# The order of additions, ReLU and hi/lo halves in the batch stage of a rule-and-tower recommendation kernel

### What is the reference?

```python
t = tanh(relu(x_not @ Wn1 + bn1) @ Wn2 + bn2)
iv = field_vectors.at[:, not_idx, :].set(t)

def pair_fuse(pairs, W1, b1, W2, b2):
    v = concatenate([iv[:, pairs[:, 0]], iv[:, pairs[:, 1]]], axis=-1)
    return relu(v @ W1 + b1) @ W2 + b2
...
z = (and_out.sum(axis=1) + or_out.sum(axis=1) + einsum('bfh,f->bh', iv, remaining)) / count
h = concatenate([z, dense_ctx], axis=1)
h = maximum(h @ W_top1 + b_top1, 0.0)
h = maximum(h @ W_top2 + b_top2, 0.0)
y = h @ W_top3
```

### What does the change do?

Three things change in the batch stage. ScalarE writes the `x_hi` halves of a tile ahead of the ReLU of the AND tile that follows. VectorE writes the `x_lo` halves of a tile ahead of the additions of the tile that follows. In an AND tile the pair that is looked up first (slot 2*tile) is also added first, and its sum is the one that ScalarE takes the ReLU of; the result still goes to that slot.

```diff
--- before.py
+++ after.py
@@ -557,9 +557,9 @@
                         act.activation(x_hi[:, cb, 4 * h:4 * h + 4, tile * P:(tile + 1) * P],
                                        bank[4 + h][:].rearrange("p (b c) -> p b c", b=4), func).then_inc(turned_hi, 1)
 
-                def relu_second(c, tile):
-
-                    slot = (2 * tile + 1) % 4
+                def relu_first(c, tile):
+
+                    slot = (2 * tile) % 4
                     act.wait_ge(added, 4 * c + tile + 1)
                     act.activation(looked[:, slot, 0, :], looked[:, slot, 0, :], ACT.Relu).then_inc(relued, 1)
 
@@ -588,10 +588,10 @@
 
                 def turn_out(c, source, tile):
 
+                    turn_hi(c, source, tile)
                     following = turn_after(c, source, tile)
                     if exists(*following) and following[1] == AND:
-                        relu_second(following[0], following[2])
-                    turn_hi(c, source, tile)
+                        relu_first(following[0], following[2])
 
                 for tile in range(TILES):
                     if tile % 2 == 0:
@@ -740,7 +740,7 @@
                         slots = [tile]
                         use = c * 4 + source
                     else:
-                        slots = [(2 * tile + 1) % 4, (2 * tile) % 4]
+                        slots = [(2 * tile) % 4, (2 * tile + 1) % 4]
                         use = c * 4 + 2 + tile // 2
                     for n, slot in enumerate(slots):
                         dve.wait_ge(looked_up[slot], 32 * (use + 1))
@@ -754,7 +754,8 @@
                             op.then_inc(first_added, 1)
                             dve.wait_ge(first_added, 4 * c + tile + 1)
                             dve.wait_ge(relued, 4 * c + tile + 1)
-                            dve.scalar_tensor_tensor(out=a, in0=a, scalar=0.0, in1=looked[:, slots[0], 0, :],
+                            first = looked[:, slots[0], 0, :]
+                            dve.scalar_tensor_tensor(out=first, in0=a, scalar=0.0, in1=first,
                                                      op0=ALU.max, op1=ALU.add).then_inc(and_summed, 1)
 
                 def turn_lo(c, source, tile):
@@ -774,10 +775,10 @@
                 add_rows(0, REMAINING, 0)
                 def turn_out(c, source, tile):
 
+                    turn_lo(c, source, tile)
                     following = turn_after(c, source, tile)
                     if exists(*following):
                         add_rows(*following)
-                    turn_lo(c, source, tile)
 
                 add_rows(0, REMAINING, 1)
                 for tile in range(TILES):
```

### What does the profiler show before the change?

How to read it: one execution, slowest core, us unless ns; L and a number is a source line. 1 busy time by engine, 2 the same in 40 slices (tenths; PEclk the granted TensorE clock), 3 DMA queues, 4 the chain that set the end, 5 groups by cost and what they waited for, 6 DMA issues and landing times.

```text
span 1559.9 us, 16328 instructions
## 1 busy us (share of the span) xinstructions
PE 1526.6 (98%) x6764; PEld 1229.7 (79%) x6764; DVE 467.4 (30%) x443; ACT 273.0 (17%) x405; POOL 174.2 (11%) x146
## 2 busy tenths in 40 slices
PE   6999999999999999999999999999999899999998
PEld 5888888888887777777777777777887777787775
DVE  4311122111122231142222331101345544435350
ACT  3111131111221131131111221111112221222121
POOL 0000000000000000000000023200004434435330
PEclk9999999999999999999999999999999999999999
DMA  7422144222243253263222352423216656647440
GB/s 286 159 100 77 69 136 169 104 101 98 76 176 99 72 199 107 73 220 99 99 99 72 109 210 98 131 96 100 94 70 212 202 185 192 203 147 245 137 161 2
DMA packets 72666, 206.09 MB, mean 132 GB/s; under 512 B 6536, under 2 KB 27144, under 8 KB 71584
## 3 DMA queue, kind: packets, MB, share of 16 engines
q1 hardware_dynamic: 16760, 86.86, 16.0%
q0 software_dynamic: 18432, 67.12, 13.5%
q10 hardware_dynamic: 37416, 51.32, 10.0%
HBM read 155.09 MB, written 50.18 MB: 132 GB/s over the span
## 4 chain that ended last, share of the span: by engine, by line
PE 94%; DMA 2%; DVE 2%; POOL 1%; issue 1%; ACT 0%; SPq 0%; POOLq 0%; ACTq 0%; DVEq 0%
PE bank L809 30%; PE bank L811 30%; PE bank L810 30%; PE bank L893 3%; DMA stage<-half,ids_now 2%; PE bank L928 1%; POOL stage L423 1%; DVE stage L748 1%; PE bank L938 0%; DMA stage<-x_pieces_in 0%; DMA stage<-w_blocks_in 0%; DVE stage L757 0%; PE bank L867 0%; PE bank L909 0%; DVE x_lo L771 0%
## 5 line engine op out<-in xcount | busy, mean ns | idle before, releaser
L809 PE MATMUL bank<-x_hi,w_hi 128*128 128x500 f32 (+2 forms) x904 | 356.3, 394 | 13.1 <-DVE w_lo L333 13.1
L809 PE MATMUL bank<-w_hi,x_hi 128*125 128x512 f32 x928 | 365.6, 394 | 0.3 <-DVE w_lo L333 0.3
L810 PE MATMUL bank<-w_lo,x_hi 128*125 128x512 f32 x928 | 365.2, 394 | 0.0
L811 PE MATMUL bank<-w_hi,x_lo 128*125 128x512 f32 x928 | 365.1, 393 | 0.0
L811 PE MATMUL bank<-x_hi,w_lo 128*128 128x500 f32 (+2 forms) x904 | 352.9, 390 | 0.0
L810 PE MATMUL bank<-x_lo,w_hi 128*128 128x500 f32 (+2 forms) x904 | 352.7, 390 | 0.0
L635 DVE CAST x_hi<-stage 128x2000 fp32r<-128x2000 f32 (+1 forms) x57 | 69.3, 1217 | 501.0 <-PE bank L811 482.2
L809 PEld LDWEIGHTS bank<-x_hi,w_hi 128*128 128x128 f32 x904 | 172.6, 191 | 47.3 <-issue 13.6
L809 PEld LDWEIGHTS bank<-w_hi,x_hi 128*125 128x125 f32 x928 | 171.7, 185 | 44.4 <-issue 0.7
L811 PEld LDWEIGHTS bank<-w_hi,x_lo 128*125 128x125 f32 x928 | 171.7, 185 | 43.9
L810 PEld LDWEIGHTS bank<-w_lo,x_hi 128*125 128x125 f32 x928 | 172.2, 186 | 42.9
(11 more groups left out here) (63 smaller groups left out, 864.5 us busy)
## 6 DMA issues: line engine op xcount, KB each, us to landing
stage<-x_pieces_in SPq DMA_DIRECT2D x29, 1000.0 KB, 5.5
half<-small ACTq DMA_DIRECT2D x116, 250.0 KB
stage<-w_blocks_in SPq DMA_DIRECT2D x52, 512.0 KB, 4.3
hidden_t<-small ACTq DMA_DIRECT2D x40, 250.0 KB
stage<-hidden_t SPq DMA_DIRECT2D x10, 1000.0 KB, 5.2
tanh_t<-small ACTq DMA_DIRECT2D x40, 250.0 KB
stage<-tanh_t SPq DMA_DIRECT2D x10, 1000.0 KB, 4.8
stage<-fold_pieces_in SPq DMA_DIRECT2D x8, 1024.0 KB, 4.8
```

Of the source, the lines that this page charges most:

```text
L809: pe.matmul(out, s_hi, m_hi, start=start, stop=False)
L810: pe.matmul(out, s_hi, m_lo, start=False, stop=False)
L811: return pe.matmul(out, s_lo, m_hi, start=False, stop=stop)
```

### How fast was the old version?

| | |
|---|---|
| time, median of 3 runs | 1554.71 us (1547.64 to 1557.87) |
| span of the profiled execution | 1559.9 us |
| that execution, TensorE busy | 1526.6 us, 98% |
| VectorE busy | 467.4 us, 30% |
| ScalarE busy | 273.0 us, 17% |
| GpSimd busy | 174.2 us, 11% |
| share of TensorE in the chain that ended last | 94% |

### What was expected?

The prediction took TensorE to bound the batch stage. It summed 7.2 us of chain and 1.5 us of clock to 8.7 us, so 1554.7 - 8.7 = 1546.0 us, with a range of 1539 to 1556 us.

### Faster or slower?

Change in run time: -0.7%.

The changed kernel took 1541.8 us (median of 10 runs, 1538.22 to 1547.07) against 1553.54 us for the kernel before (10 runs, 1544.69 to 1560.16). The ratio is 0.993 with a 95% interval of 0.9906 to 0.9953, so between 7.3 and 14.6 us were gained.

What follows compares the result with a forecast made beforehand.

Steps and rivals of the forecast that it cites:

- The place: Batch stage: TensorE is the limit and stands still chiefly once per chunk, at the third AND tile's transposes.
- The size of the wait: Third AND tile: TensorE's transposes waited 13.8 us for x_lo over four chunks, about 3.5 us in each.
- The chain taken out: Behind the third AND tile's last landing, 1.19 + 0.61 = 1.8 us leave the chain per chunk, 7.2 us in four.
- The clock: Stretches with the first three stalls: a shorter stall may give back some granted clock, at most 6.5 us, counted 1.5 us.
- The first and second AND tile: Their additions, now behind the halves of the tile before, are ready barely in time, at no cost and no gain.
- The sum: Whole kernel: 8.7 us gained, 1554.7 us to 1546.0 us; within 1% had chance 0.87.

### Why was the prediction right, and where it was too small?

The kernel became faster by 0.7%, 1541.8 us against 1553.5 us. **The main cause:** in each chunk TensorE waited for VectorE before it could transpose the third AND tile, 3.93, 2.58, 2.50 and 2.34 us in the profile before, 1.80, 0, 0 and 0 us after; and the lower TensorE clock that followed three of the four stalls (5.9 us in that execution) went with them. That this is the cause and not only goes along with it is shown by a run of the changed kernel with two more VectorE operations behind the sum of that tile, which leave its values as they are: TensorE waited there 3.85, 1.77, 2.79 and 2.19 us again, three of the four waits were followed by the lower clock, and the kernel took 1554.26 us, a ratio of 1.0001 (0.9978 to 1.0023) to the kernel before.

- **The place.** It was said that TensorE is the limit and stands still chiefly at one tile of each chunk, whose rows can be looked up only after the first AND tile was transposed. That held: between the profiled executions 10.5 us were gained between the first and third AND tile's transposes, 5.9 us right behind the third, and nothing elsewhere.
- **The size of the wait, 3.5 us a chunk.** The 13.8 us that TensorE's transposes waited for `x_lo` were read as four stalls of 3.5 us. They were six waits: two of 1.23 us stand at the first tiles of the batch stage, in both kernels, and the four at the third AND tile are 11.35 us, 3.93 us in the first chunk and 2.34 to 2.58 us in the others. The 7.2 us do not rest on this reading, but the clock term does.
- **The chain taken out, 1.8 us a chunk.** One addition (1.19 us) and `x_lo` of the tile before (0.61 us) were to leave the chain behind the last landing. They did: behind the landing stand one addition and the sum, 2.5 us (two of 1.23 us) in place of 4.2 us (2.38 + 1.22 + 0.61). As the whole gain at that place the term was too small: 7.2 us in four chunks were predicted and 10.5 us measured (9.6 us of it TensorE's idle time). What it left out is that the landing itself came 1.1 to 1.2 us earlier in the second to fourth chunk (11.5 to 11.7 us after the start of the first AND tile's transposes in place of 12.6 to 12.9), and 0.3 us in the first. Of this, 0.6 us are GpSimd's second lookup for the tile, which in the second chunk lasted 1.34 us in place of 1.96 us, as VectorE's additions fell differently beside it. With the order of the halves alone the landing came at 11.7 to 12.0 us; with the order of pairs alone at 11.1 to 11.7 us in those chunks, the lookup taking 0.99 to 1.29 us. The other 0.5 us, from the last lookup's issue to its landing, were not traced to a cause.
- **The clock, 1.5 us.** A bound of 6.5 us was read off the granted clock and 1.5 us counted. In the profiled executions it was 5.9 us, nearly the bound. This term was mis-sized: by the prediction's own numbers 1.8 us were to go out of stalls of 3.5 us, so that half of each stayed, whereas three of four vanished, and in the six traces read no lower clock came behind a stall of 1.80 us or less. For the medians the term is smaller than 5.9 us, as the clock of the kernel before differs between executions. The mean clock was 0.9967 over 26 executions of the kernel before and 0.9992 over ten of the changed one; as a share of the time these are 5.1 and 1.2 us lost, so about 3.9 us gained, an estimate. The profiled spans lie 16.2 us apart and the medians 11.7 us; 2 us of this difference are the clock by these figures, as the profiled execution before had 0.995, and the rest was not traced to a cause.
- **The first and second AND tile, no cost.** It was feared that additions that begin only behind the halves would come late. They did not: the second AND tile's transposes start 6.35, 6.34, 6.39 and 6.35 us after the first one's, where they stood at 6.34, 6.34, 6.42 and 6.35 us.
- **The sum.** 8.7 us were predicted and 11.7 us measured between the medians; the interval of the ratio (7.3 to 14.6 us) holds both. Both terms were too small, the chain as well as the clock, so no error hid another. The kernel moved by 0.7%, and within 1% had been given 0.87.

The two parts of the change don't add up. The order of pairs alone took 1543.07 us (a ratio of 0.9937 to the kernel before), the order of the halves alone 1545.62 us (0.9938), and both together gave 0.993. The times do not part the three kernels; the traces do, with 3.55, 5.48 and 1.80 us of stall left of 11.35 us. Each part takes most of the stall in the second to fourth chunk by itself, and the other then finds little left: with both, the tile is ready about 0.2 us before TensorE comes to it.

### What carries over to other kernels?

Where the limiting engine waits for a tile, write out what stands behind the last transfer's landing, and move everything that needs only earlier data ahead of it: work on the tile before, and the operand that lands first. The gain ends where the tile is ready in time, so two such moves are worth less together than the sum of both, and a move is best sized by the stall that is left. When TensorE's stalls are removed, look at the granted clock behind them as well: here about a third of the gain was there (5.9 of 16.2 us between the profiled executions).

### What did the runs show of the hardware?

- A GpSimd lookup that was issued while VectorE added two tiles in SBUF ended about 0.86 us after the end of the operation under way (1315.77 after 1314.91 us in the kernel before), and took 1.05 to 2.04 us in such cases, by how much of the operation was left; one that was issued just ahead of an addition or sum, or within the last 0.12 us of one, took 0.99 us. So moving a VectorE operation by a microsecond moves when rows land. The Trainium skill, "SBUF — State Buffer", section "SBUF: two separate sides", states that the port pair that both engines share is an exclusive lock for a whole instruction, and that a VectorE operation with two inputs in SBUF takes it against a GpSimd operation that reads SBUF; the end of the lookup behind the end of the addition agrees with it. A lookup issued beside `x_lo`, which has one input in a bank, took its 0.99 us (at 1308.04 us in the changed kernel, with `x_lo` from 1308.04 to 1308.68).
- TensorE's lower level came behind stalls as short as 2.19 us (fourth chunk of the run with two operations more) and failed to come behind one of 2.71 us (first chunk, halves alone). Where it came, 1.3 to 2.5 us of time were lost.
